# Edge stage of a graph kernel: transposes moved from TensorE to a trip through DRAM and VectorE's 32x32 squares

## The diff under test

From the second group on, the gathered rows are written to a DRAM tensor and come back by four DMAs, one per 32 features, so that 32 edges lie along 32 partitions in blocks of 32 features; one VectorE transpose in 32x32 squares makes hT of them. The edge rows are loaded a second time in the same kind of squares (`rq`), and two VectorE transposes make eR and eA. The source numbers of a group are packed into a row in DRAM, broadcast to all partitions, and compared there; `pick_src` and its products are gone. GpSimd now issues the gathers of group k + 2 ahead of the adds of group k - 2. All new DMAs are issued on the SP queue. ScalarE makes only the two ePD tiles, from eA.

```diff
 def load_group(eng, by_src, er, rq, nxt, s, k, TB, T, done, indices):
+    P, C, Q = er.shape[0], er.shape[3], er.shape[0] // TB
...
-    eng.dma_start(rb[:, s, 0:n, :], rows[:, :, C:W]).then_inc(done, 16)
+    for t in range(n):
+        tile = by_src[start + t * P:start + (t + 1) * P, :].rearrange("(q r) w -> r q w", r=Q)
+        eng.dma_start(rq[t * Q:(t + 1) * Q, s, :, :], tile).then_inc(done, 16)
...
 def sync(sp):
+    def by_quarters(k):
+        if 1 <= k < G:
+            s, n, lo = k % U, tiles(k), k * BLOCK
+            sp.wait_ge(x_in[s], 16 * (TB * (k // U) + n))
+            if k == 1:
+                h_made(sp)
+            sp.dma_start(gx[lo:lo + n * P, :].rearrange("(t p) f -> p t f", p=P), xg[:, s, 0:n, :]).then_inc(gx_out, 16)
+            if k >= 3:
+                sp.wait_ge(hT_done, k - 1)
+            sp.wait_ge(gx_out, 16 * k)
+            rows = gx[lo:lo + n * P, :].rearrange("(b r) f -> r b f", r=Q)
+            for c in range(TB):
+                into = quarters(k)[c * Q:(c + 1) * Q, :, :].rearrange("r t f -> r (t f)").rearrange("r (b w) -> r b w", w=Q)
+                sp.dma_start(into[:, 0:n * TB, :], rows[:, :, c * Q:(c + 1) * Q]).then_inc(xq_in[k % 2], 16)
+    def load_src_row(k):
+        if k < G:
+            s, e = k % 2, tiles(k) * P
+            sp.wait_ge(src_packed, 16 * (k + 1))
+            if k >= 2:
+                sp.wait_ge(same_done, k - 1)
+            sp.dma_start(srow[:, s, 0:e], src_row[0:1, k * BLOCK:k * BLOCK + e].to_broadcast([P, e])).then_inc(srow_in[s], 16)
+    def pack_src_row(k):
+        if k < G:
+            lo, e = k * BLOCK, tiles(k) * P
...
+                sp.dma_start(src_row[0, lo:lo + e].rearrange("(a b) -> a b", a=16), by_src[lo:lo + e, 0:1].rearrange("(a b) w -> a (b w)", a=16),
+                             allow_slow_non_contiguous=True).then_inc(src_packed, 16)
+    pack_src_row(0)
...
     for k in range(G + 1):
         store(k - 2)
         load(k + 2)
+        if k == 0:
+            load_src_row(0)
+            pack_src_row(1)
+        load_src_row(k + 1)
+        pack_src_row(k + 2)
+        by_quarters(k + 1)
...
 def gpsimd(pool):
...
     for k in range(G + 2):
+        gather(k + 2)
         add_rows(k - 2)
-        gather(k + 2)
...
 def vector(dve):
     def take_h(k):
...
-            nc.vector.tensor_copy(hT[:, k % 2, 0:e], BANK_HT[:, 0:e]).then_inc(hT_done, 1)
+            nc.vector.transpose(hT[:, k % 2, 0:e], quarters(k).rearrange("p t f -> p (t f)")[:, 0:e]).then_inc(hT_done, 1)
+    def features_T(k):
...
+            nc.vector.transpose(eR[:, q, :].rearrange("p (q r) -> p q r", r=Q), rq[:, s, :, W - Q:W])
+            nc.vector.transpose(eA[:, q, :].rearrange("p (q r) -> p q r", r=Q), rq[:, s, :, 0:Q]).then_inc(quads_T, 1)
     def masks(t):
...
-            dve.wait_ge(seg_ps, t + 1)
+            dve.wait_ge(srow_in[t % 2], 16 * (t // 2 + 1))
...
-            nc.vector.tensor_tensor(same[:, 0:n, :], quad[:, 0:n, 2 * P:3 * P], src.unsqueeze(2).to_broadcast([P, n, P]),
-                                    ALU.is_equal).then_inc(same_done, 1)
+            nc.vector.tensor_tensor(same[:, 0:n, :], srow[:, t % 2, 0:n * P].rearrange("p (t e) -> p t e", t=n),
+                                    src.unsqueeze(2).to_broadcast([P, n, P]), ALU.is_equal).then_inc(same_done, 1)
+            dve.wait_ge(seg_ps, t + 1)
...
         products(t, 2)
         take_h(k + 1)
+        features_T(k + 1)
         message(k, 2)
...
 def tensor(pe):
-    def rows_T(k):
...
-                for j in range(tiles(k)):
-                    last = nc.tensor.transpose(BANK_HT[:, j * P:(j + 1) * P], xg[:, k % U, j, :], ident[:, :])
-                last.then_inc(xT_done, 1)
-    def edges_T(k):
...
-                nc.tensor.transpose(BANK_A[:, 0:P], er[:, s, :, :].rearrange("p t c -> p (t c)"), ident[:, :])
-                nc.tensor.transpose(BANK_A[:, P:2 * P], rb[:, s, :, :].rearrange("p t c -> p (t c)"), ident[:, :]).then_inc(eT_ps, 1)
+    def first_rows_T():
+            pe.wait_ge(x_in[0], 16 * TB)
+            for j in range(TB):
+                last = nc.tensor.transpose(BANK_HT[:, j * P:(j + 1) * P], xg[:, 0, j, :], ident[:, :])
+            last.then_inc(xT_done, 1)
...
     def up(k, m):
         if k < G:
             pe.wait_ge(s1_done, k + 1)
-            if m == 0:
-                pe.wait_ge(eT_done, k + 1)
-            else:
+            if k or m:
                 pe.wait_ge(s2_done, 3 * k + m)
     def seg(t):
...
-            for j in range(tiles(t)):
-                rows = slice(j * Q, (j + 1) * Q)
-                last = nc.tensor.matmul(quad[:, j, 2 * P:3 * P], pick_src[rows, :], eA[rows, q, :], start=False, stop=True, skip_group_check=True)
...
         inner(t, 2)
-        rows_T(k + 1)
-        edges_T(k + 1)
         outp(k, 2)
```

More of the change, by code:

```diff
@@ L54, in run_steps, with load_group @@
         body(Step(0, c, unroll, total))
-def load_group(eng, by_src, er, rb, nxt, s, k, TB, T, done, indices):
-    P, W = er.shape[0], by_src.shape[1]
-    C = W - rb.shape[3]
+def load_group(eng, by_src, er, rq, nxt, s, k, TB, T, done, indices):
+    P, C, Q = er.shape[0], er.shape[3], er.shape[0] // TB
     start, n = k * TB * P, min(TB, T - k * TB)
     rows = by_src[start:start + n * P, :].rearrange("(t p) w -> p t w", p=P)
-    eng.dma_start(er[:, s, 0:n, 0:C], rows[:, :, 0:C]).then_inc(indices, 16)
-    eng.dma_start(rb[:, s, 0:n, :], rows[:, :, C:W]).then_inc(done, 16)
+    eng.dma_start(er[:, s, 0:n, :], rows[:, :, 0:C]).then_inc(indices, 16)
+    for t in range(n):
+        tile = by_src[start + t * P:start + (t + 1) * P, :].rearrange("(q r) w -> r q w", r=Q)
+        eng.dma_start(rq[t * Q:(t + 1) * Q, s, :, :], tile).then_inc(done, 16)
     eng.dma_start(nxt[:, s, 0:n], by_src[start + 1:start + n * P + 1, 0:1].rearrange("(t p) w -> p (t w)", p=P),
@@ L157, in gnn_kernel @@
         row_4 = sb("row_in_group", [P, 1])
-        pick_src = sb("pick_src", [P, P])
         w1_sb = sb("w1_sb", [P, NMLP, F])
@@ L184, in gnn_kernel @@
         U = 4
-        er = sb("er", [P, U, TB, Q])
-        rb = sb("rb", [P, U, TB, NRBF])
+        er = sb("er", [P, U, TB, C_RBF])
+        rq = sb("rq", [P, U, P // Q, W])
         nxt = sb("nxt", [P, U, TB])
@@ L190, in rows_there @@
         def rows_there(k):
-            return 48 * (k // U + 1) - (0 if k % U else 16)
+            each = 16 * (TB + 2)
+            short = 16 * (TB - (T - k * TB)) if k == G - 1 and T - k * TB < TB else 0
+            return each * (k // U + 1) - (0 if k % U else 16) - short
         gathered = [sem(f"gathered{i}") for i in range(U)]
@@ L449, in sync @@
                     for g in (0, 1):
-                        load_group(sp, by_src, er, rb, nxt, g, g, TB, T, rows_in[g], rows_in[g] if g else first_index_in)
+                        load_group(sp, by_src, er, rq, nxt, g, g, TB, T, rows_in[g], rows_in[g] if g else first_index_in)
             def gpsimd(pool):
@@ L486, in gpsimd @@
                 nc.gpsimd.memset(padrow[:, :, :], 0.0)
-                nc.gpsimd.memset(base[:, 0:1], 0.0)
-                nc.gpsimd.memset(er[:, :, :, :], 0.0).then_inc(s_cst, 1)
+                nc.gpsimd.memset(base[:, 0:1], 0.0).then_inc(s_cst, 1)
                 pool.wait_ge(s_cst, 3)
@@ L732, in vector @@
                         dve.wait_ge(s_dve, 5)
-                        nc.vector.tensor_scalar(pick_src[:, :], zeros[:, 0:P], row_4[:, 0:1], None, ALU.is_equal)
                         nc.vector.tensor_scalar(p_rows[:, :], row_4[:, :], float(C_D), None, ALU.is_lt)
@@ L1160, in edge_phase @@
     htab, by_src, ysum, psum, quad, sb = (env[n] for n in ("htab", "by_src", "ysum", "psum", "quad", "sb"))
-    ident, trash_by_side, trash_by_tile, p_rows, d_rows, pick_src = (
-        env[n] for n in ("ident", "trash_by_side", "trash_by_tile", "p_rows", "d_rows", "pick_src"))
+    ident, trash_by_side, trash_by_tile, p_rows, d_rows = (
+        env[n] for n in ("ident", "trash_by_side", "trash_by_tile", "p_rows", "d_rows"))
     w1_sb, w2_sb, wo_sb, b1_sb, b2_sb, wr_sb, wpp_sb, wpd_sb = (
@@ L1165, in edge_phase @@
     wait_stored, node_stored, node_made, node_drained = (env[n] for n in ("wait_stored", "node_stored", "node_made", "node_drained"))
-    er, rb, nxt, rows_in, first_index_in, rows_there, x_in, U = (
-        env[n] for n in ("er", "rb", "nxt", "rows_in", "first_index_in", "rows_there", "gathered", "U"))
+    er, rq, nxt, rows_in, first_index_in, rows_there, x_in, U = (
+        env[n] for n in ("er", "rq", "nxt", "rows_in", "first_index_in", "rows_there", "gathered", "U"))
     xg, s1, s2, s3, urow = (env[n] for n in ("yin", "s1", "s2", "s3", "rowout"))
@@ L1188, in edge_phase @@
     same = sb("same", [P, TB, P])
+    srow = sb("src_in_every_row", [P, 2, BLOCK])
+    QSLOT = 8 + ND
+    gx = nc.dram_tensor("gathered_rows", [T * P, F], fp32, kind="Internal").ap()
     gram = sb("gram", [P, TB, 2, P])
@@ L1214, in edge_phase @@
```

(76 more changed lines are left out.)

## The computation

```python
def _resmlp(x, w1, b1, w2, b2, wout):
    h = x + jnp.dot(_silu(jnp.dot(_silu(x), w1) + b1), w2) + b2
    return jnp.dot(_silu(h), wout)

h = jnp.maximum(_layernorm(x), 0.0)
gs = rbf @ w_rs                                  # rbf: edge_attr_32
gp = (rbf @ w_rp)[:, None, :] * pij[:, :, None]  # pij: edge_attr_3
gd = (rbf @ w_rd)[:, None, :] * dij[:, :, None]  # dij: edge_attr_5
xx = resmlp0(h); xs = resmlp1(h)[idx_j]; xp = resmlp2(h)[idx_j]; xd = resmlp3(h)[idx_j]
s = xx + segment_sum(gs * xs, idx_i)
p = segment_sum(gp * xp[:, None, :], idx_i)
d = segment_sum(gd * xd[:, None, :], idx_i)
pa, pb = split(p @ w_pp, 2); da, db = split(d @ w_pd, 2)
y = s + (pa * pb).sum(-2) + (da * db).sum(-2)
out = x + resmlp4(y)                             # idx_i: src, idx_j: dst
```

## Where the time went without the edit

| | |
|---|---|
| time, median of 3 runs | 1154.97 us (1154.65 to 1156.29) |
| time of the profiled execution | 1155.17 us |
| its span | 1153.2 us |
| busy PE | 1089.9 us (95%) |
| busy DVE | 697.1 us (60%) |
| busy ACT | 744.6 us (65%) |
| busy POOL | 464.4 us (40%) |
| chain that ended last | PE 85%, DVE 8%, DMA 2%, issue 2% |

### Profiler output for the unedited kernel

The page is one execution under the profiler, slowest core; times in us unless marked ns, Lnnn a source line. Parts: engine busy times, 40 slices in busy tenths (PEclk is TensorE's granted clock), DMA queues, the critical chain, the costliest instruction groups (busy, mean ns, idle before and its releaser), DMA issues.

```text
span 1153.2 us, 23250 instructions
## 1 busy us (share of the span) xinstructions
PE 1089.9 (95%) x6607; PEld 731.1 (63%) x6607; DVE 697.1 (60%) x2394; ACT 744.6 (65%) x1423; POOL 464.4 (40%) x426
## 2 busy tenths in 40 slices
PE   3799999999996899999999999999879999999998
PEld 2466766767773466666666666676636666666665
DVE  9999885987762365565655656556534444444431
ACT  2488999879996455656555565655446666666654
POOL 3077774077775335465554655545410000000000
PEclk9999999999998799999999999999999999999999
DMA  8389789568855124333333333334349999999983
GB/s 258 107 268 346 252 258 297 206 215 256 255 189 154 34 46 71 69 47 55 50 55 60 47 55 50 55 58 83 53 95 276 274 279 265 280 267 277 268 271 138
DMA packets 252142, 191.52 MB, mean 166 GB/s; under 512 B 152370, under 2 KB 176858, under 8 KB 251919
## 3 DMA queue, kind: packets, MB, share of 16 engines
q1 hardware_dynamic: 213726, 145.36, 43.7%
q0 software_dynamic: 24208, 19.29, 10.8%
q10 hardware_dynamic: 14112, 25.70, 6.2%
HBM read 94.06 MB, written 96.20 MB: 165 GB/s over the span
## 4 chain that ended last, share of the span: by engine, by line
PE 85%; DVE 8%; DMA 2%; issue 2%; SPq 1%; ACT 1%; POOL 0%; POOLq 0%; ACTq 0%; DVEq 0%
PE quad L1094 8%; PE bank L1108 8%; PE bank L1666 6%; PE bank L860 6%; PE quad L843 6%; PE bank L1676 6%; PE quad L1100 6%; PE bank L1740 4%; PE quad L850 4%; PE bank L1708 4%; PE bank L1741 4%; PE quad L828 2%; DVE stat L523 2%; DVE onehot L635 2%; PE quad L1750 2%; PE quad L1083 2%
## 5 line engine op out<-in xcount | busy, mean ns | idle before, releaser
L1320 POOL DMA_INDIRECT node_sums<-rowout,row_i x98 | 154.9, 1581 | 189.3 <-ACT rowout L1582 166.8
L1015 DVE TENSOR_TENSOR rowout<-bank,xin 128x512 f32<-128x512 f32 x98 | 67.8, 692 | 142.6 <-PE bank L1108 141.7
L1353 DVE SCALAR_TENSOR_TENSOR h<-bank,b_sb,hT 128x512 f32<-128x512 f32 (+1 forms) x75 | 55.5, 740 | 139.9 <-PE bank L1676 139.9
L1108 PEld LDWEIGHTS bank<-wo_sb,s 128*128 128x128 f32 x784 | 102.8, 192 | 47.7 <-issue 47.7
L467 POOL DMA_INDIRECT edges_by_src<-pay,rank_i x98 | 99.5, 1015 | 68.8 <-DVE rank_i L664 39.9
L467 POOL DMA_INDIRECT edges_by_low<-pay,rank_i x98 | 100.0, 1020 | 61.6 <-DVE rank_i L664 31.4
L860 PEld LDWEIGHTS bank<-wo_sb,s 128*128 128x128 f32 x720 | 94.5, 192 | 42.5 <-issue 42.5
L753 ACT ACTIVATE xn<-xin,nbias,rnorm 128x128 f32<-128x128 f32 x216 | 103.6, 491 | 14.7 <-DVE nbias L574 14.7
L72 POOL DMA_INDIRECT yin<-node_h,er x98 | 94.8, 967 | 38.5 <-issue 29.2
L1108 PE MATMUL bank<-wo_sb,s 128*128 128x128 f32 x784 | 103.5, 275 | 0.9 <-DVE rowout L1015 0.9
L1094 PE MATMUL quad<-s,w_sb 128*128 128x512 f32 x196 | 101.9, 602 | 1.4 <-ACT s L1032 0.7
(11 more groups left out here) (213 smaller groups left out, 2345.2 us busy)
## 6 DMA issues: line engine op xcount, KB each, us to landing
xin<-in_x_dram SPq DMA_DIRECT2D x196, 256.0 KB, 3.7
node_h<-xn SPq DMA_DIRECT2D x98, 256.0 KB, 2.7
out_dram<-rowout ACTq DMA_DIRECT2D x98, 256.0 KB, 3.6
node_sums<-rowout SPq DMA_DIRECT2D x90, 256.0 KB
yin<-node_sums SPq DMA_DIRECT2D x53, 256.0 KB, 3.7
yin<-node_sums SPq DMA_DIRECT2D x180, 64.0 KB, 3.3
border_sums_by_tile<-border_sums SPq DMA_DIRECT2D x24, 256.0 KB, 2.1
node_sums<-zeros SPq DMA_DIRECT2D x8, 256.0 KB
```

Of the source, the lines that this page charges most:

```text
L1108: last = nc.tensor.matmul(BANK_O[:, j * P:(j + 1) * P], s3[:, s, j * P:(j + 1) * P], wo_sb[:, m, :], start=True, stop=True)
L1320: nc.gpsimd.indirect_dma_start(out=ysum, out_offset=bass.IndirectOffsetOnAxis(ap=row_i[:, t % 2, j:j + 1], axis=0), in_=urow[:, t % 2, j, ...
```

## A guess before measuring

TensorE was taken to bound the edge stage: 1155 us less 21 us for 24 groups and about 2 us at its start gives 1132; about 7 us lost to the SP chain and shared DMA engines makes 1140, range 1129 to 1164.

## Timing with the edit

Slower: a run takes 15.7% more time than it did.

The changed kernel takes 1336.99 us, median of 8 runs (1331.4 to 1341.61), against 1155.4 us (1154.65 to 1156.83, 8 runs) before: a ratio of 1.157, 95% interval 1.154 to 1.159. It is 16% slower. The profiled execution took 1333.39 us with a span of 1330.7 us.

What follows compares the result with a forecast made beforehand.

Steps and rivals of the forecast that it cites:

- What TensorE is spared: Edge stage, each group: four row transposes 0.44 us, two edge-feature transposes 0.22, four pick_src products 0.22; 0.88 us in all.
- The 2 us that were to be won at the start of the stage: Start of the edge stage: about 2 us more may go, as first matmuls no longer stand behind ScalarE's copies.
- A loop through the SP queue, right at the limit: From same through write and quarters, ending about 717.3 to 717.9, hT 0.7 us later; hT must be ready about 718.
- The broadcast ahead of the write was to cost 1 us: SP queue: the write of gathered rows takes 2.1 us, perhaps 1 us more behind the broadcast of another 256 KB.
- the 0.3 us forecast: Each group: about 0.3 of the 0.88 us is lost to the SP chain and shared DMA engines; 7 us over 24.
- three issues of about 0.5 us, the write of the gathered rows (256 KB: 2.1 us): SP queue after same: three issues of about 0.5 us, then the write at 2.1 us, perhaps 1 us more.
- slower case of 1167 us: Write and quarters land 1.3 us later; loop 18.6 us instead of 18.08; chance of slower by over 0.2%: 0.22.

## Review

### Why the prediction was wrong

It forecast 1140 us, with a range up to 1164 and a chance of 0.72 of faster; the kernel takes 1337 us and is 16% slower.

**The main cause.** Per group of four edge tiles a DMA packs 512 source numbers of 4 bytes from DRAM to DRAM. It takes 9.3 to 9.4 us by itself. The change issues it on the SP queue right ahead of the write of the gathered rows, and that write, of 256 KB, is signalled complete only after about 10 us. It lands in 3.5 us behind the same broadcast when the packing goes through SBUF, and in 2.4 us in the kernel that has no packing and no broadcast. The write is in a loop that all groups pass one after another: the comparison `same`, the write, the four quarter loads, hT (the transposed rows), the first matmuls, `same` again. So each group lasts about 25.6 us (hT of group 2 starts at 426.34, of group 23 at 963.63) where it lasted 18.08: 21 x 7.5 = 158 us of the 177.5 us of span. Another 16.6 us were lost before group 2 (its hT started at 409.76 before), where the SP queue waits for two packings of 9.3 and 9.4 us in a row and the first write stands behind a third. With the packing merely issued behind the quarter loads the kernel took 1164.1 us, with the packing done through SBUF 1150.7 us, with the source numbers left to TensorE 1138.1 us.

**What TensorE is spared: right.** It was said to be 0.88 us in a group, of which the six transposes are 0.66 us. With the six removed and the source numbers left to TensorE a group took 17.42 us, 0.66 us less than before. With the rows transposed by TensorE again, so that only the two transposes of the edge features and the pick_src products are removed, it took 17.64 us, 0.44 us less, as their terms say. The 2 us that were to be won at the start of the stage became a loss in the changed kernel.

**A loop through the SP queue, right at the limit: right in form.** The prediction named that chain and its order. Its terms add up to an end at 717.0 to 718.0, a little wider than the 717.3 to 717.9 that it gives, which changes nothing. The broadcast ahead of the write was to cost 1 us, and the write took 3.5 us with it and 2.4 us without. With the slow words gone, the loop is still on the chain and a group takes 17.59 us, 0.39 us above the 17.20 us that the removed matmuls would give, against the 0.3 us forecast. That the two sizes are so near is in part luck: that kernel has one DMA more in each group, the profiled execution took 1144.0 us, and the median was 1150.7 us, above the 1140 us forecast.

**The step that failed** is the term "three issues of about 0.5 us, the write of the gathered rows (256 KB: 2.1 us)". It priced the packing by its issue alone. The forecast for the write was at most 2.1 + 1 us; it measured about 10 us. A DMA of 2 KB looks cheap: the load of the next edge's source number for every edge (`nxt`), as many 4-byte words from the same table, landed in 2.3 us before. But that one writes to SBUF and the packing to DRAM. And the prediction counted the broadcast as an obstacle for the write behind it, but not the packing, which stands nearer. Its slower case of 1167 us had the same gap: it added 1.3 us of delay to the write, where the runs show about 7.

**A term that was not there: the clock.** TensorE stands idle for about 6 us in each group, and its granted clock falls. Busy time by stretches of the changed kernel (length; PE, PEld, DVE, ACT, POOL; granted clock; DMA share, GB/s):

```profile
703.00:704.00 1.00, 0.23 (x11) 0.00 (x0) 0.00 (x0) 0.00 (x0) 0.92 (x1) 1.00 0.93 98
...
708.00:709.00 1.00, 0.00 (x0) 0.00 (x0) 1.00 (x4) 0.33 (x1) 0.00 (x0) 0.67 0.00 0
709.00:710.00 1.00, 0.65 (x1) 0.50 (x2) 0.96 (x4) 1.00 (x4) 0.00 (x0) 0.50 0.00 0
...
712.00:713.00 1.00, 1.00 (x21) 0.78 (x17) 0.00 (x0) 0.15 (x1) 0.00 (x0) 0.50 0.54 104
```

The matmuls after the gap run at 0.50 (1.2 GHz): the first pair takes 2.07 us where it took 1.06. From the start of that pair to the end of the first MLP product behind it the chain takes 8.4 us here (709.35 to 717.77), against 5.6 us before (719.83 to 725.44). The last piece of each, of the changed kernel and then of the kernel before:

```profile
716.90 0.87 PE bank L1736 x2
```

```profile
724.58 0.86 PE bank L1676 x2
```

Over 21 groups of the changed kernel this stretch takes 7.2 to 8.7 us, 7.9 us on average. So some 2.3 us of the 7.5 us lost in a group are the clock's, paid because the gap is there. An estimate for this one group, which lasts 26.13 us: less its 2.8 us for the clock, and with a write of 3.5 us in place of 9.95, it would last about 16.9 us, less than TensorE's own work of 17.20 us.

### What to carry to other kernels

Price a DMA by what it writes and into which memory, not by its bytes alone: here 512 words of 4 bytes took 2.3 us into SBUF and 9.3 us from DRAM to DRAM, and a detour through a small SBUF tile removed the price. Then look at what is issued behind a slow DMA, not only at what waits for it: in a loop through one queue a transfer that nobody needs soon can set the period, and moving it behind the urgent ones costs one line. In a stage that is bound by TensorE, look at the granted clock behind each wait: here a gap of about 6 us in each group cost some 2.3 us more in slower matmuls.

### What the runs showed of the hardware

- 512 words of 4 bytes, DRAM to DRAM, took 9.3 to 9.4 us; as many from the same table into SBUF 2.3 us. The Trainium skill, "DMA: Bandwidth & Descriptors", section "Specifications", says that below 512 bytes a DMA engine does read-modify-write and does not reach line rate. The trace agrees in direction for the words that went to DRAM; those that went to SBUF, of the same size, show little of it.
- DMAs in flight beside the packing were signalled late. Nearly all bytes of a 256 KB write were through in under 4 us, and it was told complete after 9.3 us, which is 10.0 us after the issue of the packing right ahead of it. Where the packing was issued some 4.6 us ahead of 256 KB of border sums, these took 5.6 us in place of 2.2, which is again some 10 us after its issue; GpSimd's adds, on another queue, took 6.3 us in place of 3.4. The same page of the Trainium skill, section "Queues, rings and completion order", says that an engine's increment of the semaphore lands only after every earlier write of that engine, across its queues. By that rule these delays are the packing's writes, and the trace agrees; that it is the rule and not plain sharing of the engines was not separated here.
- VectorE's transpose of fp32 in 32x32 squares cost what a copy costs: 0.71 us for 128x512 and 0.27 us for 128x128, against 0.69 us for the copy of 128x512 out of PSUM in the kernel before.
